# One head's scores of the next step issued ahead of the second contexts, in a two-layer decoder

**Trace summary.** The page is one execution under the profiler, slowest core; times in us unless marked ns, Lnnn a source line. Parts: engine busy times, 40 slices in busy tenths (PEclk is TensorE's granted clock), DMA queues, the critical chain, the costliest instruction groups (busy, mean ns, idle before and its releaser), DMA issues.

```text
span 145.0 us, 2703 instructions; the slowest of 8 cores (142.2 to 145.0 us)
## 1 busy us (share of the span) xinstructions
PE 128.7 (89%) x958; PEld 75.1 (52%) x958; DVE 99.5 (69%) x272; ACT 58.1 (40%) x123; POOL 38.4 (26%) x99
## 2 busy tenths in 40 slices
PE   6998999995698899999979999999999998998950
PEld 2656676653263453334444466676966662553720
DVE  1489999887458999887944853443777885756361
ACT  3119999424227998667701104221011122600210
POOL 0034422947112855522001400002532003001001
PEclk9999999999559999999999999999999999999996
DMA  4999700338900000000000799930000000000000
GB/s 109 245 303 321 245 28 2 110 114 183 294 34 0 0 5 0 0 0 5 0 0 0 235 300 314 298 140 0 0 0 5 0 0 0 0 0 2 0 5 18
DMA packets 3617, 12.01 MB, mean 83 GB/s; under 512 B 546, under 2 KB 2227, under 8 KB 3188
## 3 DMA queue, kind: packets, MB, share of 16 engines
q1 hardware_dynamic: 3172, 10.82, 24.8%
q10 hardware_dynamic: 432, 1.02, 2.5%
HBM read 10.98 MB, written 0.85 MB: 82 GB/s over the span
## 4 chain that ended last, share of the span: by engine, by line
PE 51%; DVE 13%; issue 11%; DMA 10%; POOL 6%; ACT 5%; SPq 2%; POOLq 1%; DVEq 0%
DMA mask_col<-in_mask_t 5%; DVE maxB L1570 5%; PE bank L747 4%; PE bank L1008 4%; PE act_ring L539 4%; DMA kh_buf<-k_dram 4%; ACT sp_buf L1218 3%; PE bank L714 3%; PE act_ring L1036 3%; PE act_ring L732 3%; PE bank L1025 3%; POOL kh_buf L2024 2%; PE bank L539 2%; PE bank L627 1%; DMA k_dram<-kh_buf 1%
## 5 line engine op out<-in xcount | busy, mean ns | idle before, releaser
L1570 DVE TENSOR_REDUCE maxB<-bank 128x1 f32<-128x512 f32 x32 | 20.0, 683 | 4.3 <-PE bank L714 4.3
L539 PE MATMUL act_ring<-identb 128*128 128x512 bf16 x49 | 14.1, 381 | 0.0
L1218 ACT ACTIVATE sp_buf<-sp_buf,neg_max 128x128 f32<-128x128 f32 (+1 forms) x32 | 11.7, 443 | 2.1 <-DVE neg_max L1515 2.1
L714 PE MATMUL bank<-kh_buf,qv_buf 64*128 64x512 bf16 x32 | 9.3, 412 | 3.0 <-DMA kh_buf<-k_dram 1.4
L1985 POOL TENSOR_SCALAR_AFFINE_SELECT sp_buf<-sp_buf 128x256 f32<-128x256 f32 (+1 forms) x12 | 5.8, 486 | 16.5 <-DVE sp_buf L1507 16.5
L732 PE MATMUL act_ring<-qB,kh_buf 64*128 64x256 bf16 x64 | 9.5, 270 | 0.0
L2099 POOL TENSOR_TENSOR rstd<-var_eps,minus_half 128x2 f32<-128x2 f32 x3 | 2.1, 696 | 27.2 <-DVE var_eps L1869 10.9
L1507 DVE TENSOR_TENSOR sp_buf<-bank,rel_q 128x512 f32<-128x512 f32 x12 | 8.1, 678 | 1.3 <-PE bank L627 1.3
L539 PE MATMUL bank<-identb 128*128 128x512 bf16 x30 | 8.8, 411 | 0.0
L1830 DVE SCALAR_TENSOR_TENSOR sp_buf<-bank,inv_var,big 128x260 f32<-128x260 f32 x16 | 6.7, 482 | 2.3 <-PE bank L1025 2.3
L1515 DVE TENSOR_REDUCE neg_max<-sp_buf 128x2 f32<-128x512 f32 (+1 forms) x12 | 7.9, 669 | 0.0
(11 more groups left out here) (343 smaller groups left out, 270.8 us busy)
## 6 DMA issues: line engine op xcount, KB each, us to landing
big<-in_light_consts SPq DMA_DIRECT2D x1, 2596.5 KB, 12.6
early<-in_w_light SPq DMA_DIRECT2D x1, 1920.0 KB, 17.7
wf<-in_w_ffn SPq DMA_DIRECT2D x1, 1024.0 KB, 8.0
wr<-in_w_routed SPq DMA_DIRECT2D x1, 899.0 KB, 13.9
early<-in_w_xattn SPq DMA_DIRECT2D x1, 841.5 KB, 8.8
kh_buf<-k_dram SPq DMA_DIRECT2D x4, 192.0 KB
cst<-in_consts ACTq DMA_DIRECT2D x1, 544.0 KB, 6.8
wf<-in_w_ffn SPq DMA_DIRECT2D x1, 512.0 KB, 12.1
```

What stands on the lines that cost most here:

```text
L539: mm(bank[:, 0:512].rearrange("p (k n) -> p k n", n=P), identb[:, :], identb[:, :].rearrange("p (o n) -> p o n", o=1).to_broadcast([P, 512 ...
L714: mm(ps[:, :], qB[rows, b % 2, pair, t * P:(t + 1) * P], kB[rows, b % 2, pair, :], start=True, stop=True).then_inc(dve_full, 1)
L1218: last = nc.scalar.activation(probs[:, n % 4, k * keys:(k + 1) * keys], scores[:, n % NSC, k * keys:(k + 1) * keys], ACT.Exp, bias=neg_max ...
L1570: v.tensor_reduce(maxB[:, b, t, 2 * pair + i:2 * pair + i + 1], ps[:, :], AX.X, ALU.max)\
```

**Starting point.**

- time, median of 3 runs: 147.43 us (145.88 to 149.42)
- the profiled execution, its own time: 146.82 us
- its span, slowest core (core 4): 145.0 us
- spans of the 8 cores: 142.2 to 145.0 us
- granted TensorE clock, mean of a core: 0.964 to 0.992
- PE busy: 128.7 us, 89%
- DVE busy: 99.5 us, 69%
- ACT busy: 58.1 us, 40%
- POOL busy: 38.4 us, 26%
- row maxima on DVE (L1570): 32 times, 683 ns each, 20.0 us
- score matmuls on PE (L714): 32 times, 412 ns each, 9.3 us

**Computes.**

```python
qh = (q @ Wq.T + bq).reshape(B, Sq, H, D).transpose(0, 2, 1, 3)
kh = (k @ Wk.T + bk).reshape(B, Skv, H, D).transpose(0, 2, 1, 3)
vh = (v @ Wv.T + bv).reshape(B, Skv, H, D).transpose(0, 2, 1, 3)
attn = jnp.einsum('bhqd,bhkd->bhqk', qh, kh) * D ** (-0.5)
attn = jnp.where(safe[:, None, None, :], attn, -jnp.inf)
attn = jax.nn.softmax(attn, axis=-1)
out = jnp.einsum('bhqk,bhkd->bhqd', attn, vh)
out = out.transpose(0, 2, 1, 3).reshape(B, Sq, E) @ Wo.T + bo
x = layernorm(x + out)
```

**Modification.** In steps 4 to 6 TensorE issues the scores of head 0, query half 0, of the next step ahead of the step's second contexts. Steps 5 to 7 then begin with head 1 alone. The order in which the banks are filled and read stays as it was, and no instruction is added.

```diff
-            def scores_B(n, t):
+            def scores_B(n, t, heads=(0, 1)):
 
                 b, pair = divmod(n, HP)
                 if n == 0 and t == 0:
                     pe.wait_ge(stacks_ready[0], 16 * STACK_DMAS)
                 if t == 0:
                     pe.wait_ge(qB_ready, n + 1)
-                for i in range(2):
+                for i in heads:
                     rows = slice(PR * i, PR * (i + 1))
                     ps = for_dve(maxB_ready, 4 * n + 2 * t + i + 1)
                     mm(ps[:, :], qB[rows, b % 2, pair, t * P:(t + 1) * P], kB[rows, b % 2, pair, :],
...
                 m, half = divmod(s - HPG, 2)
                 if 0 <= s < NPAIR:
-                    scores_B(s, 0)
+                    scores_B(s, 0, (0, 1) if s <= HPG else (1,))
                 if 2 <= s < NPAIR:
                     scores_BT(s - 2, 0)
...
                     scores_BT(s - 2, 1)
                 if 1 <= s < NPAIR:
                     maxima_B(s - 1)
+                if HPG <= s < NPAIR - 1:
+                    scores_B(s + 1, 0, (0,))
                 if 0 <= m < 2:
                     context_B(m, 2 * half + 1)
```

**Outcome.** Faster: a run takes 1.2% less time than it did.

The changed kernel takes 145.26 us (median of 6, 144.82 to 152.98) beside 147.49 us of the kernel before; the ratio is 0.9876, 95% interval 0.9837 to 0.9915. A later comparison gave 0.9954, interval 0.9919 to 0.9989 (in the experiments). In some executions one die runs some per cent slower, whatever the kernel; the medians include them and the ratios leave them out. So it is faster, by something between 0.1 and 1.6%, and two traces tell the size much better than the times do.

What follows compares the result with a forecast made beforehand. The prediction took steps 4 to 7 as a TensorE-VectorE loop with VectorE fed late; 1.40 us of idle time removed less 0.15 returning gave 1.25 us off 147.43, hence 146.2 us, range 144.5 to 147.8.

Steps and rivals of the forecast that it cites:

- What bounds the stage: Steps 4 to 7: a two-engine loop of about 3.35 us, VectorE working 2.77 and idling 0.58, released by the score matmul.
- as TensorE stops waiting for banks: Later steps: the reason given why idle time ahead of the second maximum would be less than 0.15 us.
- The idle time that goes: Ahead of the first maxima of steps 5, 6 and 7: 0.24, 0.58 and 0.58 us go, 1.40 in all.
- What comes back: VectorE waiting for the second head's score after the first maximum: 0.15 us idle at worst, less later; 0.15 taken off.
- The split: The two heads' scores, issued together before, are separated: the early one delays the contexts, the second starts beside transposed scores.
- the early score's price: On TensorE ahead of the second contexts: the early score delays them by 0.23 us.
- the overlap: At a step's start, the second head's score can start beside head 0's transposed scores, which use the other half of rows.
- The gain reaches the end: Behind step 7 TensorE waits for VectorE's addition, then a chain of matmuls follows, so the gain should reach the end.
- The sum: Whole program: 1.40 - 0.15 = 1.25 us saved, 0.85% of 147.43, hence 146.2 us.
- The way to the other side: Stack late or split pair not hidden: three steps each pay 0.23 us, gaining nothing, 148.1 us; called unlikely.

Runs made afterwards that it cites:

- A later comparison: The changed kernel, unaltered, in five rounds beside the kernel before: ratio 0.9954, medians 146.22 and 146.94 us.

**Why the time came out near the prediction, though its mechanism was the wrong one.**

**The main cause.** The change saves 1.16 us in the second half of the first cross-attention, because TensorE's queue is no longer held up there by a wait for a bank. (The stretch told of here runs from VectorE's first maximum of step 4 to TensorE's first transposed scores behind step 7: 12.95 us before, 11.79 after.) Each step puts four banks of scores through a ring of three (a fifth use is the transposed maxima), so the fourth score needs the bank that VectorE's first maximum gives back. In the kernel before, TensorE's queue ran contexts, the pair of first scores, transposed scores, third score, fourth score; the fourth came up while the first maximum (0.69 us) was still running, had its weight load wait 0.52 us, and held the next contexts behind it. A step was a loop of TensorE through this one maximum, 3.35 us. Issued ahead of the contexts, the first score has its maximum finished before the fourth score comes up (62.66 us of the span, and 62.86), and a step is 2.94 us, all of it TensorE's own work. From the third score to the contexts a step took 0.83 us and takes 0.45: 0.38 of the 0.41 us that a step lost. Three boundaries of about 0.4 us give the 1.16. The direct evidence: with nothing issued early and only the fourth score moved behind the first contexts, so that its bank was free by then, the stretch fell from 12.95 to 11.90 us, by 1.05 us. That kernel takes the wait out of four steps and the change out of three, so the like figure is that of one step: 3.35 us before, 3.04 with the fourth score moved, 2.94 with the change.

**What bounds the stage: wrong.** The prediction said that the loop runs over VectorE's work (2.77 us) and its 0.58 us of idle time, released by a score that comes late behind the contexts. With half of each maximum left out, VectorE's work in a step fell to 1.71 us; the idle time of 0.58 us stayed, and the step became shorter by 0.26 us, what one maximum had lost, and not by what four had. With both heads' scores issued early, VectorE had no idle time at all ahead of its first two maxima, and the stretch was still 12.16 us, 0.37 longer than with the change: the second early score got its bank only behind VectorE's last maximum of the step, and the contexts were held 0.46 us by the pair instead of 0.32 by the lone score. The idle time was a consequence of TensorE's long step. The prediction named the right wait in half a clause ("as TensorE stops waiting for banks") and gave it no price. The row that showed it was there in the trace before: the fourth score's weight load with 0.52 us of idle time released by a maximum, and a chain of waits that passes through a single maximum of each step.

**The idle time that goes, 1.40 us: right as a count, by luck as a sum.** The first maxima of steps 5, 6 and 7 did start without their 0.24, 0.58 and 0.58 us. But the step's length didn't depend on that idle time, so it was luck that the sum built on it came near: less the 0.35 us that came back it gives 1.05, and the trace has 1.16.

**What comes back, 0.15 us "at worst, less in the later steps": mis-sized.** The wait of the second maximum measured 0.17 us in step 6 and 0.18 in step 7, none in step 5, 0.35 in all, and it didn't shrink. It could not: in these steps TensorE takes 2.94 us and VectorE has 2.77 us to do, so 0.17 us of each is idle wherever it falls. A step of VectorE at 2.77 us, on which the sum rested, isn't reached.

**The split: the early score's price mis-sized, the overlap right.** The prediction let the early score delay the contexts by 0.23 us, the figure of a pair followed by work on half of the rows; ahead of contexts, which use all rows, a lone score took 0.32 us (61.54 to 61.86). It also gave the first maximum 0.62 us, the mean of four, where the first of a step takes 0.69. For the wait of the second maximum these two errors nearly cancel, so that its 0.15 us looks like the 0.17 of a single step. The second head's score started in the same instant as the transposed scores of head 0 (both 62.41), as the prediction said it could. The Trainium skill, "TensorE: Matmul & The Clock Gate", Part 3 on packing small matmuls, says that matmuls on different row groups run concurrently; the rows agree, with starts that are equal to 0.01 us. Up to the third score the split cost nothing net: the early score (0.32 us) and the time from the second score to the third (62.41 to 62.72) make 0.63 us, and the pair up to the third score took 0.66 (60.29 to 60.95 in the kernel before).

**The gain reaches the end: right.** What follows the stretch took 78.0 to 78.1 us on every core before and after.

**The sum, 1.25 us predicted, 1.16 measured in the trace.** The whole program's time gave a ratio of 0.9876 (0.9837 to 0.9915) in one comparison and 0.9954 (0.9919 to 0.9989) in another; 1.16 of 147.4 us is 0.992, inside the second interval and just outside the first. In the two profiled executions the spans of the slowest cores differ by 1.9 us, and what is beyond the 1.16 stands ahead of the stretch: the first maximum of step 4 on the slowest core stood at 54.03 us before and 53.23 after, 0.80 us apart, with the same work up to there. From 36 to 43.5 us these cores were granted 0.54 and 0.77 of the full clock (the one at the lower level, 1.2 GHz, in nearly all of it, the other in about half), while others of the same executions kept 1.00, the level of 2.4 GHz. How long a core stayed at the lower level differed between cores and executions. That this also made the first comparison's ratio so low is likely, but not shown.

**The way to the other side** (a late query stack, or a pair whose split isn't hidden) didn't come about: the stacks were ready, and no transposed score, context or exponential became longer.

What stays open: with the change a step has 0.45 us from the third score to the contexts, and with the fourth score moved away 0.30; how much of that difference is the fourth score's own work, and how much the transposed scores that now run beside the third, was not separated. A ring of four banks, in which the fourth score would not wait at all, was not tried.

**What to carry to other kernels.**

When two engines hand banks to each other through a ring shorter than the batch, look at the producer first: the instruction that waits for a bank also holds everything behind it in its queue, and its wait for the consumer, not the consumer's idle time, may be the loop. Halving the consumer's work in both kernels is a cheap test: if the step shrinks by one unit of it and not by all, the path goes through one buffer's release (here 0.26 us, one maximum's 0.27, and not four). The remedy is then either to start the first buffer earlier or to issue the waiting instruction later, behind independent work; here each was worth about one microsecond.

**What the runs showed of the hardware beyond what was expected.**

A score matmul of 512 columns on half of the rows, alone, holds TensorE for 0.32 us when work on all rows follows it (61.54 to 61.86, with the change), and for 0.22 us when work on half of the rows follows (61.68 to 61.90, with the fourth score moved). A pair on the two halves, both banks free, takes 0.23 us ahead of work on one half (63.63 to 63.86, in the kernel before). So the second of two such matmuls was nearly free there, and what came behind mattered as much as the matmul itself.

Eight cores with the same program repeated a stretch of 12 us to 0.02 us, while their starts into it lay between 51.2 and 54.0 us in one execution of the kernel before. For a question on one stage, the stage's length in the trace told within one execution what five rounds of times told to 0.35%.
